# A ring of fourteen slots for gathered rows, streamed rows in attention buffers, and reordered preparation and layer ends

## The edit

The ring in the layers has 14 slots in place of 10. Its space comes from the six buffers of streamed count rows and the two of kept sums, which move into tiles that only the attention phase used. The first chunk of a layer has 4 tiles in place of 8, and the later ones begin 4 tiles earlier; there are still 67. At the last chunk, the node work comes ahead of the sums. In `prepare`, the index lists are loaded from GpSimd's queue and the node rows from SyncE's without the lists between them; GpSimd clears only the ones' columns of the row buffers; and VectorE starts the statistics before it copies the turned and folded weights.

```diff
+BEGUN = WIDTH // 2
-WORK = -(-(LAST_TILE - FIRST_TILE) // WIDTH)
+WORK = -(-(LAST_TILE - FIRST_TILE - BEGUN) // WIDTH) + 1
+BEGUN_PAIRS = BEGUN // DEPTH
...
-QUADS = 10
+QUADS = 14
...
+            blanks = m.node_rows.rearrange("p k j c -> p (k j) c")[:, :, 0:WIDE].rearrange("p r (h c) -> p r h c", c=HW)
+            nc.gpsimd.memset(blanks[:, :, :, HD], 0.0).then_inc(s["blank"].sem, 1)
+
+            def load_list(out, in_):
+                pool.dma_start(out, in_).then_inc(s["indices"], 16)
+
+            edge_dst = a["dst_edges"].rearrange("c e -> (c e)")
+            pool.dma_start(m.pair_dram.rearrange("(n o) -> n o", o=1),
+                           bass.AP(tensor=edge_dst.tensor, offset=edge_dst.offset + FIRST_TILE * P, ap=[[DEPTH * P, PAIRS], [1, 1]]),
+                           allow_slow_non_contiguous=True).then_inc(s["pairs"], 16)
+            pool.wait_ge(s["no_run"].sem, 1)
+            load_list(m.dst, a["dst"])
+            load_list(m.src[:], a["src"])
-            nc.gpsimd.memset(m.node_rows.rearrange("p k j c -> p (k j c)"), 0.0).then_inc(s["blank"].sem, 1)
-            nc.gpsimd.iota(m.lane_at[:], [[-WIDTH * PITCH, WORK]], base=MARGIN - PITCH * FIRST_TILE, channel_multiplier=1,
+            nc.gpsimd.iota(m.lane_at[:, 0:1], [[0, 1]], base=-window_base(0), channel_multiplier=1,
+                           allow_small_or_imprecise_dtypes=True)
+            nc.gpsimd.iota(m.lane_at[:, 1:WORK], [[-WIDTH * PITCH, WORK - 1]], base=-window_base(1), channel_multiplier=1,
+            pool.wait_ge(s["pairs"], 16)
+            load_list(m.pair_first, m.pair_dram[None, :].to_broadcast([P, PAIRS]))
...
-            edge_dst = a["dst_edges"].rearrange("c e -> (c e)")
-            for g in range(1, 5):
+            for g in range(1, GROUPS):
-            sp.dma_start(m.pair_dram.rearrange("(n o) -> n o", o=1),
-                         bass.AP(tensor=edge_dst.tensor, offset=edge_dst.offset + FIRST_TILE * P, ap=[[DEPTH * P, PAIRS], [1, 1]]), allow_slow_non_contiguous=True).then_inc(s["pairs"], 16)
-            sp.wait_ge(s["no_run"].sem, 1)
-            load_list(m.dst, a["dst"])
-            load_rows(5)
-            load_list(m.src[:], a["src"])
-            sp.wait_ge(s["pairs"], 16)
-            load_rows(6)
...
             nc.vector.memset(m.first[:, 0:1], 0)
             nc.vector.memset(m.first_all[:, 0:1], 0)
             nc.vector.memset(m.lin_c, -1).then_inc(s["no_run"].sem, 1)
-            dve.wait_ge(s["tr_w"].sem, 1)
-            for j in range(2):
-                last = nc.vector.tensor_copy(m.w_nodeT[:, j, :], m.ps[:, 4 + j, 0:D])
-            last.then_inc(s["wt_done"].sem, 1)
+            for n in range(2 * GROUP):
+                statistics(n)
+                if n:
+                    moments(n - 1)
+                if n == GROUP:
+                    dve.wait_ge(s["tr_w"].sem, 1)
+                    for j in range(2):
+                        last = nc.vector.tensor_copy(m.w_nodeT[:, j, :], m.ps[:, 4 + j, 0:D])
+                    last.then_inc(s["wt_done"].sem, 1)
+                elif n == GROUP + 1:
+                    scale_of(0)
+            moments(2 * GROUP - 1)
             dve.wait_ge(s["fold"].sem, 1)
             nc.vector.tensor_copy(m.w_node[:, :, D:D + 2 * HEADS * KINDS],
                                   m.ps[:, 6:8, 0:2 * HEADS * KINDS]).then_inc(s["folded"].sem, 1)
-            for n in range(17):
-                statistics(n)
-                if n:
-                    moments(n - 1)
-                if n == GROUP + 1:
-                    scale_of(0)
             scale_of(1)
             for n in range(BLOCKS):
                 if n % GROUP == GROUP - 1 and n // GROUP + 2 < GROUPS:
                     scale_of(n // GROUP + 2)
                 evacuate(n)
-                if n + 17 < BLOCKS:
-                    statistics(n + 17)
-                if n + 16 < BLOCKS:
-                    moments(n + 16)
+                fresh = [k for k in ([n + 17] if n > 2 else [2 * GROUP + 2 * n, 2 * GROUP + 2 * n + 1]) if k < BLOCKS]
+                for k in fresh:
+                    statistics(k)
+                for k in fresh:
+                    moments(k)
                 if n >= LISTS_FROM and n % 2 == 0:
                     i = (n - LISTS_FROM) // 2
                     if i < 7:
...
 DENSE_LAST = 56
+def chunk_tiles(q):
+    at = FIRST_TILE + q * WIDTH - (WIDTH - BEGUN if q else 0)
+    return range(at, min(at + (WIDTH if q else BEGUN), LAST_TILE))
+def window_base(q):
+    return PITCH * chunk_tiles(q)[0] - MARGIN
+def window_cols(q):
+    return PITCH * len(chunk_tiles(q)) + 2 * MARGIN
 def part_of(col):
     return max(part for part in range(PASSES) if PASS_AT[part] <= col)
...
-                sp.dma_start(m.a_rows[:, k, 0:PASS_COLS[part]],
+                sp.dma_start(m.a_rows[k][:, 0:PASS_COLS[part]],
...
-                    last = nc.tensor.matmul(m.ps[:, 2 + half, 0:cols], m.m_rows[:, k, half * P:(half + 1) * P], m.a_rows[:, k, 0:cols],
+                    last = nc.tensor.matmul(m.ps[:, 2 + half, 0:cols], m.m_rows[:, k, half * P:(half + 1) * P], m.a_rows[k][:, 0:cols],
...
                             sweep_step(w, done)
                             done += 1
 
+                    def node():
+                        if i is not None:
+                            turn(w, i - 1)
+                            dense((done + steps_done(q) + 1) // 2)
+                            combine(w, i, q)
+                        dense(steps_done(q))
+                        if i is not None:
+                            project(w, i - 1)
+
+                    if q == WORK - 1:
+                        flip(w, q - 1)
+                        node()
                     pe.wait_ge(s["onehot"].sem, s["onehot"].done(u))
                     pe.wait_ge(s["kept"].sem, s["kept"].free(u))
                     sums(0)
-                    if q:
+                    if 0 < q < WORK - 1:
                         flip(w, q - 1)
                     sums(1)
-                    if i is not None:
-                        turn(w, i - 1)
-                        dense((done + steps_done(q) + 1) // 2)
-                        combine(w, i, q)
-                    dense(steps_done(q))
-                    if i is not None:
-                        project(w, i - 1)
+                    if q < WORK - 1:
+                        node()
 
                 def late(i):
                     if i == BLOCKS - 1:
...
                 def chunk(q):
                     nonlocal turns
                     i = w.slot_at(q)
-                    keep(w, q)
+                    if q < WORK - 1:
+                        keep(w, q)
                     if i is not None:
                         first(w, i)
                         second(w, i)
+                    if q == WORK - 1:
+                        keep(w, q)
                     if turns < PASSES and steps_done(q) >= (turns + 1) * BLOCKS:
                         turn(w, turns)
                         turns += 1
...
         assert at[0] == layer_cols
         at[0] = 0
         m.quad_ring = part(ring, QUADS * LANES * D).rearrange("p (k t c) -> p k t c", k=QUADS, t=LANES)
-        m.a_rows = part(ring, STREAM * HALF).rearrange("p (k e) -> p k e", k=STREAM)
-        m.kept_sums = part(ring, 2 * D).rearrange("p (k n) -> p k n", k=2)
         assert at[0] <= ring_cols
+        hot = m.one_hot[:].rearrange("p k t n -> p (k t n)")
+        m.a_rows = [hot[:, k * HALF:(k + 1) * HALF] for k in range(3)]
+        m.a_rows += [m.dst_rel[:, 0:HALF], m.w_node[:].rearrange("p k n -> p (k n)")[:, 0:HALF], work[:, layer_cols:layer_cols + HALF]]
+        assert len(m.a_rows) == STREAM and layer_cols + HALF <= max(attend_cols, layer_cols)
+        m.kept_sums = m.sums_out_t[:].rearrange("p k n -> p (k n)")[:, 0:2 * D].rearrange("p (k n) -> p k n", k=2)
 
         at[0] = 0
         m.g_scores = root[:, 0:CHUNKS * TILES * HEADS].rearrange("p (t h) -> p t h", h=HEADS)
```

More of the change, by code:

```diff
@@ L201, in _ @@
                                a["L0_gnn_attn_r"][h]).then_inc(s["right_in"], 16)
+            blanks = m.node_rows.rearrange("p k j c -> p (k j) c")[:, :, 0:WIDE].rearrange("p r (h c) -> p r h c", c=HW)
[7 more added lines that the diff above has]
+            pool.wait_ge(s["no_run"].sem, 1)
+            load_list(m.first[:, 1:CHUNKS], a["chunk_first"][:, 1:CHUNKS])
+            load_list(m.first_all[:, 1:CHUNKS], a["chunk_first"][:, 1:CHUNKS].to_broadcast([P, CHUNKS - 1]))
+            load_list(m.dst, a["dst"])
+            load_list(m.lin_a, a["dst_line"])
+            load_list(m.lin_b, a["dst_line_before"])
+            load_list(m.last_all, a["chunk_last"].to_broadcast([P, CHUNKS]))
+            load_list(m.floor_all, a["chunk_floor"].to_broadcast([P, CHUNKS]))
+            load_list(m.lin_c[0:P - 1], edge_dst[RUN:RUN + (P - 1) * LINE].rearrange("(q j) -> q j", j=LINE))
```

(47 more changed lines are left out.)

## The program it belongs to

```python
def sage_conv(x, src, dst, pW, pb, lW, lb, rW):
    msg = jax.nn.relu(x @ pW + pb)[src]
    agg = jax.ops.segment_sum(msg, dst, num_segments=N)
    deg = jax.ops.segment_sum(jnp.ones((src.shape[0],), msg.dtype), dst, num_segments=N)
    mean = agg / jnp.maximum(deg, 1.0)[:, None]
    out = mean @ lW + lb + x @ rW
    nrm = jnp.maximum(jnp.linalg.norm(out, axis=-1, keepdims=True), EPS_NORM)
    return out / nrm

h = jnp.maximum(_layernorm(x, axis=-1), 0.0)
x = x + attention(h, edge_attr_16, edge_attr_4, ...)      # projection, edge softmax, weighted segment sum
h = jnp.maximum(_layernorm(x, axis=-1), 0.0)
h = silu(sage_conv(h, ..., l=0)); h = silu(sage_conv(h, ..., l=1)); h = sage_conv(h, ..., l=2)
x = x + layernorm(h) * ln_w + ln_b
```

## Where the time went without the edit

| | before |
|---|---|
| time, median of 3 runs | 4240.61 us (4237.23 to 4249.03) |
| profiled execution, its own time | 4246.05 us |
| its span | 4243.5 us |
| TensorE busy | 3185.6 us (75%) |
| GpSimd busy | 2553.4 us (60%) |
| VectorE busy | 1553.8 us (37%) |
| ScalarE busy | 1007.7 us (24%) |
| phase `prepare` | about 0 to 110 us |
| phase `attention` | about 114 to 1777 us |
| first gather of each layer | 1781.60, 2601.17, 3417.46 us |

### One profiled run, no edit

The page is one execution under the profiler, slowest core; times in us unless marked ns, Lnnn a source line. Parts: engine busy times, 40 slices in busy tenths (PEclk is TensorE's granted clock), DMA queues, the critical chain, the costliest instruction groups (busy, mean ns, idle before and its releaser), DMA issues. The chain is left out here.

```text
span 4243.5 us, 42753 instructions
## 1 busy us (share of the span) xinstructions
PE 3185.6 (75%) x12377; PEld 1779.8 (42%) x12377; DVE 1553.8 (37%) x5367; ACT 1007.7 (24%) x2500; POOL 2553.4 (60%) x2673
## 2 busy tenths in 40 slices
PE   7378888867767665567988975888988758788874
PEld 5266666645545443323433432333434323333332
DVE  5167765533434332302322322122322312334335
ACT  4255555533333332201111111011111100000000
POOL 2466665666666667265666664666666556666663
PEclk9588788866777666778999988899999878898986
DMA  6488888644444442255766643666666346677762
GB/s 195 141 269 265 266 276 268 191 110 132 124 127 125 121 118 80 97 175 179 219 206 217 208 153 125 195 198 215 206 214 211 109 151 212 217 227 223 223 194 68
DMA packets 473895, 769.05 MB, mean 181 GB/s; under 512 B 119527, under 2 KB 294525, under 8 KB 473660
## 3 DMA queue, kind: packets, MB, share of 16 engines
q1 hardware_dynamic: 349932, 437.52, 31.8%
q0 software_dynamic: 123344, 328.76, 26.9%
q10 hardware_dynamic: 384, 0.00, 0.0%
HBM read 658.09 MB, written 107.88 MB: 181 GB/s over the span
## 5 line engine op out<-in xcount | busy, mean ns | idle before, releaser
L1161 POOL DMA_INDIRECT ring<-message_table,src_index x1593 | 1514.7, 951 | 964.6 <-issue 438.4
L1227 PE MATMUL ps<-ring,attention_work 128*128 128x512 f32 x2352 | 1175.3, 639 | 164.7 <-issue 103.8
L562 POOL DMA_INDIRECT ring<-attention_table,src_index x784 | 759.7, 969 | 508.1 <-issue 210.9
L1227 PEld LDWEIGHTS ps<-ring,attention_work 128*128 128x128 f32 x2352 | 461.2, 203 | 714.7 <-issue 679.4
L1720 PE MATMUL ps<-ring,one_hot 128*128 128x265 f32 x1568 | 619.0, 505 | 168.4 <-issue 166.6
L1720 PEld LDWEIGHTS ps<-ring,one_hot 128*128 128x128 f32 x1568 | 345.3, 243 | 262.1 <-issue 231.6
L1452 ACT ACTIVATE ring<-ps 128x256 f32<-128x256 f32 (+1 forms) x201 | 76.8, 382 | 1439.0 <-DMA attention_work<-run_flags 1326.7
L1681 PEld LDWEIGHTS ps<-attention_work 128*128 128x128 f32 x1568 | 314.2, 244 | 108.7 <-issue 35.0
L1367 DVE TENSOR_TENSOR attention_work<-attention_work,ps 128x160 f32<-128x160 f32 (+2 forms) x231 | 65.4, 295 | 793.0 <-DMA root<-in_x 557.2
L1297 PE MATMUL ps<-ring,attention_work 128*32 128x256 f32 x3186 | 290.9, 414 | 37.1 <-issue 33.6
L571 POOL DMA_INDIRECT dense_adjacency<-times,cell x261 | 256.7, 983 | 79.5 <-issue 79.5
(11 more groups left out here) (171 smaller groups left out, 3071.6 us busy)
## 6 DMA issues: line engine op xcount, KB each, us to landing
ring<-dense_adjacency SPq DMA_DIRECT2D x588, 256.0 KB
attention_work<-message_table SPq DMA_DIRECT2D x588, 128.0 KB
attention_work<-in_dst_edges SPq DMA_DIRECT2D x112, 448.0 KB
dense_adjacency<-root SPq DMA_DIRECT2D x49, 1024.0 KB
ring<-message_table,src_index POOLq DMA_INDIRECT x1593
attention_sums<-sums_out SPq DMA_DIRECT2D x112, 132.5 KB
ring<-attention_table,src_index POOLq DMA_INDIRECT x784
message_table<-attention_work SPq DMA_DIRECT2D x98, 128.0 KB
```

The costliest lines, as they stand in the source:

```text
L562: pool.indirect_dma_start(m.ring[:, k, t, 0:cols], None, table, bass.IndirectOffsetOnAxis(ap=m.src[:, at:at + 1], axis=0)).then_inc(s[f"ro ...
L1161: pool.indirect_dma_start(m.quad_ring[:, k, j, :], None, m.tables[w.l], bass.IndirectOffsetOnAxis(ap=m.src[:, t:t + 1], axis=0)).then_inc( ...
L1227: last = nc.tensor.matmul(m.ps[:, 2 + half, 0:cols], m.m_rows[:, k, half * P:(half + 1) * P], m.a_rows[:, k, 0:cols], start=(j == 0), stop ...
```

## Expected

It took TensorE as nearly full during the layers' dense steps, with gathers and short chains between engines bounding the stretch between layers. Gains of 36, 6 and 5 us sum to 47, giving 4194; with some taken off, 4203 us, between 4150 and 4262.

## On the chip

Run time stayed within half a per cent, up by 0.45%.

The change made the kernel slower: 4267.51 us, median of 21 runs, against 4247.17 us for the kernel before on the same chip, also 21 runs. The ratio is 1.0045, 95% interval 1.0029 to 1.0061. In a later session, on one chip again, it was 1.0048 (1.0026 to 1.0069).

The account below looks back on a forecast made before the run.

Parts of the forecast that it names:

- GpSimd's 115.8 us of waits for a slot: In layer 1, 51 waits; 14 slots put GpSimd 16 gathers ahead when dense steps end: 12 us a layer, 36 in all.
- way to the other side: At layer starts, a ring of 52 gathers delays the first sums' release 15 us each: 4275 us; chance of slower 0.19.
- Preparation: Before attention: statistics start earlier and list loads between node rows go, a gain of 5 us.
- The seam: GpSimd's 35.4 us idle before a layer's first gather shortens some 2 us; with the half first chunk, 6 us for three layers.
- the half first chunk: At a layer's start, lets the first sums begin sooner; with the seam, 6 us for three layers.
- The moved buffers: Buffers moved to make space for the layers' ring: said to cost nothing.

## Looking back

### Why the kernel became slower, and where the prediction was wrong

The prediction was 4203 us, between 4150 and 4262, some 38 us below the kernel before. Measured were 4267.5 us, 20 us above it.

The main cause is the deeper ring. While GpSimd issues gathers without a pause, TensorE is held back, and a ring of 14 slots lets the filling burst of each layer be 60 gathers long where 10 slots allowed 40. In the held stretch TensorE does 7 or 8 matmuls per 20 us, and 58 right after it. The size of the ring shows it by itself. With all else as changed, 6, 10 and 14 slots gave first bursts of 20, 44 and 60 gathers, the second chunk of 8 tiles copied out at 31, 62 and 84 us, and ratios of 0.9869, 0.9983 and 1.0045 to the kernel before. The 14 slots and the buffers moved for them alone, in the old kernel, gave 1.0100 (1.0068 to 1.0131), some 42 us.

What the change took and gave in the layers, from the timelines of the kernels before and after: the last dense matmul of a layer came 18.2, 20.5 and 22.6 us later after the layer's first gather, 61.3 us in all. From there to the layer's end it was 7.1, 6.2 and 6.3 us shorter. That leaves 41.7 us lost in the layers.

Point by point:

- The prediction said that GpSimd's 115.8 us of waits for a slot in a layer make room for a gain, since with 14 slots it would be 16 gathers ahead when the dense steps end: 12 us a layer, 36 us in all, with nothing set against it for filling the ring. This is the step that failed. The end of a layer did get shorter, but by 19.6 us in all. And the 16 more gathers must be issued somewhere: they are issued in one piece with the first 40, while the engine that bounds the layer is held back, and that cost 61.3 us. TensorE bounds the dense steps (592 of 700 us busy), so what it lost at the start was never made up: the lag was 17 us at the sixth chunk and 17 to 21 us at the last with dense steps. The waits of GpSimd stayed at 112.8 us.
- The prediction's way to the other side was that the first sums' signal reached ScalarE only after GpSimd had filled its ring, so that 52 gathers would delay it by 15 us a layer, which gave 4275 us. Its direction and size were about right, its working only in part. The burst was 60 gathers. The signal of the first sums does not wait for the burst to end: with 14 slots alone it came at 51 to 58 us, 22 us and more before the end of a burst of 64. What slid was the second chunk's, and with it every later one, by 18 to 23 us at the last dense matmul. The end of a layer, said to stay as long, gave back 19.6 us, and preparation gave more than was reckoned. That the time of 4275 us lies so near is in part luck, since these errors partly offset each other. The prediction gave a slower kernel a chance of 0.19 and read this way from one row, which was too little. More rows bore on it: in the three layers of the kernel before, the first copy came 4.2, 4.4 and 6.5 us after a burst of 40 gathers, and in its attention phase the first engine to go on did so 4.4 us after a burst of 49.
- Preparation was put at 5 us. It gave 11.3 us in the two profiles: attention's first gather came at 102.58 in place of 113.84. The term was too small.
- The seam, which is the idle time between two layers, and the half first chunk were put at 6 us. The first chunk was indeed copied out at 33 to 36 us in place of 54 to 56, but the second at 84 in place of 59 to 68, so the half chunk couldn't help. With 10 slots all the rest of the change together, preparation with it, was worth 0.17% (0.03% to 0.32%), 7 us. That leaves nothing to be seen for the seam and the half chunk beside the preparation. The order of the node work at a layer's end wasn't tried alone.
- The moved buffers were said to cost nothing. What they cost by themselves wasn't measured. The kernel with 6 slots has them too and is 1.3% faster than the kernel before, so they aren't the cause.

What holds TensorE back is not settled. Three things are shown. It depends on how GpSimd issues its gathers, and not on how far TensorE has come: small clears on GpSimd, 5.9 us of them after every 8 gathers and with no wait for TensorE, brought the second chunk's copy from 84.2 to 24.4 us in the same launch. It isn't the load on the DMA engines: in the second 20 us of a layer whose pauses waited for GpSimd's own last rows (2.1 to 4.9 us), 15 gathers ran beside 77 matmuls and 247 GB/s were moved; without pauses it was 16 gathers, 29 matmuls and 120 GB/s. And it isn't the clock, which was still full when TensorE became sparse. Whether the pause in issuing counts or the landing of the last rows, 2 to 5 us later, was not told apart. Nor was it whether the matmuls themselves are held or the signals of their ends.

The Trainium skill says in "SBUF — State Buffer", section "Who interferes with whom", that only the port pair of VectorE and GpSimd causes contention in SBUF. If that were all, TensorE would run through a burst of gathers unhindered, and the deeper ring would have been worth the 19.6 us of the layers' ends (an estimate). In this kernel TensorE was not unhindered, with 7 matmuls in 20 us beside 17 gathers. No run shows in which part of the chip the hold lies, so either the rule has an exception or the hold lies outside SBUF.

### What to carry to other kernels

A deeper ring for prefetched rows isn't free where the producer is quicker than the consumer. It is filled once per phase, and if the filling disturbs the engine that bounds the phase, each slot costs its issue time there. Here that was 61.3 us at the starts of three layers, for 19.6 us given back at their ends. Try a smaller ring beside a larger one; here 6 slots beat 10, and 10 beat 14. Holding GpSimd back at the start alone did not help: with 14 slots still to fill, the long burst only came later, and the time was 1.6% above the kernel before. When an engine's waits all end a few us after another engine comes to rest, treat that as a cause to be tested and not as an oddity of the trace.

### What the runs showed of the hardware

A gather of 128 rows of 1 KB took GpSimd 0.95 us and 0.30 us to the next. In an unbroken sequence of them the signals of TensorE's dense steps came on time for about the first 16 us, some 13 gathers; the second signal after that came 24 us late. In the rest of the burst its matmuls of 512 columns followed each other at 2.8 us in place of 0.43. After bursts of 40 gathers the waiting engines went on 4.2 to 6.5 us after the last one, after the bursts of 60 it was 9.3 to 9.6 us.

With a pause after the first 12 gathers and then after every 8, the layer's start had 77 and 54 matmuls (pauses of 2.1 to 4.9 us, until the rows had landed) or 67 and 41 (5.9 us of small clears) in the second and third 20 us, against 29 and 7 without.

In the middle of the layers, where GpSimd issues 8 gathers and stops for some 2 us, many of ScalarE's copies started 1.7 to 1.9 us after GpSimd's last gather, though the last of their sums stood in the trace 5 to 8 us before. That looks like the same hold, but GpSimd stops there because it waits for the same signal, and no run shows which of the two causes the other.
